# Macaron block on one core: another order for the batch-1 projections and fewer, larger fetches of q/k pairs

### Which function is being tuned?

```python
x = x + 0.5 * ffn(layernorm(x))     # 8 experts, the 2 best per token, hidden 512, exact gelu
x = x + attention(layernorm(x))
x = x + 0.5 * ffn(layernorm(x))
```

```python
q = einsum('bnd,hkd->bnhk', x, query_proj)
k = einsum('bnd,hkd->bnhk', x, key_proj)
v = einsum('bnd,hvd->bnhv', x, value_proj)
sim = einsum('bnkh,bmhk->bnhm', q, k)      # the names of q's two last axes are swapped here
attn = softmax(sim * 0.25, axis=1)         # over n, the query tokens
o = einsum('bnhm,bmhv->bnhv', attn, v)
out = einsum('bnhv,dhv->bnd', o, output_proj)
```

### What does the change do?

Three things change, all in the attention.

- *Order in batch 1.* TensorE, ScalarE and VectorE take one q/k unit and two V units in turn, as in batch 0 (units 8 to 15, V16 to V31).
- *Fetch of a pair.* Four transfers of 64 rows of 4 KB instead of eight of 32 rows. The queries' high and low parts are read in one transfer, twice, into every second partition; each of the keys' parts is read in one transfer whose source gives every row twice. The staging of unit 9 moves behind the first pair's transfers.
- *First heads.* TensorE does the scores of heads 0 and 1 after unit 12 and its V units (FIRST = 12). VectorE takes the maxima of heads 0 and 1 after its parts of units 12 and 13, ScalarE their exponentials after its parts of units 13 and 14. Head 2's scores follow after all units.

```diff
         VA, VALL = 16, 2 * NT
         UNITS = [(what, hg, g) for g in range(GR) for what in range(2) for hg in range(2)]
-        PAIR_DMAS = 8
+        PAIR_DMAS = 4
+        FIRST = 12
...
                 cols = slice(b * N, (b + 1) * N)
-                for what, tile in enumerate((qs, ks)):
-                    for part in range(2):
-                        rows = qkd[what, 2 * p:2 * p + 2, :, part, cols].rearrange("h k n -> (h k) n")
-                        for copy in range(2):
-                            block = (2 * part + copy, 2 * copy + part)[what]
-                            sp.dma_start(tile[block:P:4, u, :].bitcast(F32), rows).then_inc(s_pair[u], 16)
+                queries = qkd[0, 2 * p:2 * p + 2, :, :, cols].rearrange("h k s n -> (h k s) n")
+                for copy in range(2):
+                    sp.dma_start(qs[copy:P:2, u, :].bitcast(F32), queries).then_inc(s_pair[u], 16)
+                for part in range(2):
+                    keys = qkd[1, 2 * p:2 * p + 2, :, part, cols].rearrange("h k n -> (h k) n")
+                    sp.dma_start(ks[part:P:2, u, :].bitcast(F32),
+                                 keys.unsqueeze(1).broadcast_to([2 * KD, 2, N])).then_inc(s_pair[u], 16)
...
-            for n in range(HALF + 2):
+            for n in range(HALF + 1):
                 stage(n)
...
             load_pair(0)
-            for n in range(HALF + 2, len(UNITS)):
+            for n in range(HALF + 1, len(UNITS)):
                 stage(n)
...
-            for u in range(8, len(UNITS), 2):
+            for u in range(HALF, len(UNITS)):
                 queries(u)
-                queries(u + 1)
-                values(u + 8)
-                values(u + 9)
-            for unit in range(24, 28):
-                values(unit)
-            pe.wait_ge(n.res, GR)
-            scores([0, 1])
-            values(28)
-            values(29)
+                values(2 * u)
+                values(2 * u + 1)
+                if u == FIRST:
+                    pe.wait_ge(n.res, GR)
+                    scores([0, 1])
             pe.wait_ge(s_qklo, len(UNITS))
             scores([2])
-            values(30)
-            values(31)
             scores([3, 4])
...
-            for n in range(8, len(UNITS), 2):
-                high_part(n)
-                high_part(n + 1)
-                values(n + 8)
-            values(24)
-            values(26)
-            values(28)
-
...
+            for n in range(HALF, len(UNITS)):
+                high_part(n)
+                values(2 * n)
+                if n in (FIRST + 1, FIRST + 2):
+                    exps(n - FIRST - 1)
...
-                exps(u)
-                if u == 0:
-                    values(30)
+                if u >= 2:
+                    exps(u)
...
-            for u in range(8, len(UNITS), 2):
-                low_part(u)
-                low_part(u + 1)
-                values(u + 9)
-            values(25)
-            values(27)
-
...
+            for u in range(HALF, len(UNITS)):
+                low_part(u)
+                values(2 * u + 1)
+                if u in (FIRST, FIRST + 1):
+                    maxima(u - FIRST)
...
-            for u in range(HEADS):
+            inverses(0)
+            for u in range(2, HEADS):
                 maxima(u)
-                if u < 2:
-                    values(29 + 2 * u)
-                if u % 2 == 1 and u >= 3:
+                if u % 2 == 1 and u >= 5:
                     inverses((u - 3) // 2)
```

### Where does the old version spend its time?

One profiled execution on the slowest core, in us unless ns is written; L12 is line 12 of the kernel. 1 busy time (PEld: TensorE's weight loads), 2 busy tenths in 40 slices (PEclk: granted clock), 3 DMA queues, 4 the chain that ended last, 5 costly groups with the idle time before them and its releaser, 6 DMA issues.

```text
span 797.3 us, 11852 instructions
## 1 busy us (share of the span) xinstructions
PE 776.5 (97%) x3638; PEld 467.6 (59%) x3638; DVE 676.5 (85%) x1347; ACT 615.9 (77%) x1018; POOL 201.3 (25%) x262
## 2 busy tenths in 40 slices
PE   7989999999979999999999999999999899999998
PEld 5868888888763333333333332333498688888886
DVE  7878887889747999999999999999647878878786
ACT  4868676676646999999999999999715676767763
POOL 3116523343300111111111112111112037333331
PEclk8999999999998999999999999999999999999999
DMA  6041312110483111111311111110000133202111
GB/s 176 1 162 53 107 54 106 53 53 1 155 287 87 53 54 53 54 54 53 106 54 54 53 54 53 53 54 1 2 1 1 35 128 115 96 8 99 54 53 53
DMA packets 26437, 54.66 MB, mean 69 GB/s; under 512 B 6288, under 2 KB 11792, under 8 KB 24336
## 3 DMA queue, kind: packets, MB, share of 16 engines
q1 hardware_dynamic: 26384, 54.00, 20.4%
HBM read 44.42 MB, written 9.57 MB: 68 GB/s over the span
## 4 chain that ended last, share of the span: by engine, by line
PE 89%; DVE 5%; DMA 2%; ACT 1%; SPq 1%; issue 1%; POOL 0%; DVEq 0%; ACTq 0%
PE ps L930 29%; PE ps L918 10%; PE ps L368 7%; PE ps L369 7%; PE ps L379 7%; PE ps L370 7%; PE ps L380 7%; PE ps L381 7%; PE ps L937 4%; DMA w2raw<-in_w 1%; PE ps L350 1%; DVE hlo L645 1%; ACT ef L1021 1%; DMA xt<-in_x 1%; PE ps L903 1%
## 5 line engine op out<-in xcount | busy, mean ns | idle before, releaser
L1087 DVE TENSOR_SCALAR_CACHE_REDUCE ef<-ps 128x1024 f32<-128x1024 f32 x256 | 307.4, 1214 | 7.9 <-PE ps L918 1.4
L1021 ACT ACTIVATE ef<-ef,nmax 128x1024 f32<-128x1024 f32 x256 | 293.9, 1148 | 8.9 <-DVE ef L1087 2.3
L930 PE MATMUL ps<-ef,vs 128*64 128x512 f32 x1024 | 249.5, 608 | 0.2
L454 ACT ACTIVATE ps<-ps,b_sb 128x512 f32<-128x512 f32 x256 | 169.0, 663 | 94.4 <-PE ps L370 92.5
L645 DVE TENSOR_TENSOR hlo<-ps,hhi 128x512 fp32r<-128x512 f32 x256 | 165.6, 686 | 5.0 <-ACT ps L454 0.7
L930 PEld LDWEIGHTS ps<-ef,vs 128*64 128x64 f32 x1024 | 62.9, 136 | 121.0 <-issue 108.4
L641 DVE CAST hhi<-ps 128x512 fp32r<-128x512 f32 x128 | 87.7, 685 | 53.2 <-ACT ps L454 53.2
L1126 POOL TENSOR_TENSOR vs<-V,rsum 128x128 f32<-128x128 f32 x128 | 51.1, 400 | 303.0 <-DVE rsum L1093 303.0
L501 POOL TENSOR_TENSOR acc<-acc,ysc 128x512 f32<-128x512 f32 x55 | 70.7, 1288 | 150.8 <-DVE ysc L668 150.1
L368 PE MATMUL ps<-xhi,w1lo 128*128 128x512 f32 x256 | 102.8, 402 | 0.7 <-DVE hlo L645 0.7
L379 PE MATMUL ps<-hhi,w2lo 128*128 128x512 f32 x256 | 101.4, 396 | 0.8 <-DVE gT L716 0.8
(11 more groups left out here) (98 smaller groups left out, 674.4 us busy)
## 6 DMA issues: line engine op xcount, KB each, us to landing
gb<-gates SPq DMA_DIRECT2D x16, 1024.0 KB, 4.7
qs<-qk_parts SPq DMA_DIRECT2D x64, 128.0 KB, 2.5
ks<-qk_parts SPq DMA_DIRECT2D x64, 128.0 KB, 2.6
w1raw<-in_w SPq DMA_DIRECT2D x16, 256.0 KB, 4.9
w2raw<-in_w SPq DMA_DIRECT2D x16, 256.0 KB, 5.4
qk_parts<-sthi SPq DMA_DIRECT2D x16, 256.0 KB, 2.5
qk_parts<-stlo SPq DMA_DIRECT2D x16, 256.0 KB, 3.0
xt<-in_x SPq DMA_DIRECT2D x4, 256.0 KB, 4.0
```

The lines of the kernel that those rows point to most:

```text
L454: nc.scalar.activation(bank(mc), bank(mc), ACT.Gelu, bias=b1_sb[:, u, mc:mc + 1]).then_inc(F.gelu, 1)
L930: last = nc.tensor.matmul(bank(6 + half)[x * VD:(x + 1) * VD, :], vs[:, t % VRING, x * VD:(x + 1) * VD], ef[:, (2 * t + x) % ERING, half * ...
L1021: nc.scalar.activation(ef[:, c, :], ef[:, c, :], ACT.Exp, scale=-1.0, bias=nmax[:, c:c + 1], accum_out=esum[:, c:c + 1]).then_inc(s_exp, 1)
L1087: nc.vector.tensor_scalar(ef[:, c, :], bank(slot_bank(u), 2), -1.0, None, ALU.mult, ALU.min, accum_out=nmax[:, c:c + 1]).then_inc(s_max, 1)
```

### How fast was the old version?

| | |
|---|---|
| median of three runs | 797.97 us (797.12 to 799.83) |
| the profiled execution | 799.08 us |
| its span, from first to last instruction | 797.3 us |
| mean granted TensorE clock | 0.989 of 2.4 GHz |
| busy: TensorE, VectorE, ScalarE, GpSimd | 97%, 85%, 77%, 25% |
| pair transfers (qs and ks) | 128 of 128 KB |
| staging transfers (sthi and stlo) | 32 of 256 KB |

### What was predicted before the run?

TensorE was taken to bound the kernel, on the chain of waits for 89% of the span, with two idle holes before the attention loop. Median 797.97 us less 6.4 gave 791.6, range 789.4 to 794.6.

### Faster or slower?

The edit saved 0.72% of the run time.

The changed kernel takes 791.82 us (median of 14 runs, 788.87 to 795.84), the kernel before 798.17 on the same chip (14 runs, 795.86 to 801.51): a ratio of 0.9928, with a 95% interval of 0.9911 to 0.9945, or 6.4 us less. The profiled execution took 790.52 us (span 788.7). In it unit 8 starts at 222.67 us instead of 221.58 (a stretch at low clock near 45 us in this execution, ahead of all that the change touches), so 1.09 us are taken off wherever a time is set beside one of before.

The account below looks back on a forecast made before the run.

Parts of the forecast that it names:

- The sum: Whole kernel: median 797.97 us less the 6.4 us gained before the loop gives 791.6; chance 0.60.
- the 1.64 us of low clock at the loop's start: First loop step: 4.17 us instead of 2.53 at low clock, a loss of 1.64 us left as it is.
- rival 1: Clock at the loop's start: 790.0 us without a low stretch, 793.2 with one more; chance 0.20, half each way.
- rival 3: Pair load: key transfers run on few DMA engines; with two, net 3.7 us lost, 801.7 us; chance 0.05.
- The order: Batch 1 units: rounds of 2.10 us, scores at 232.08, ScalarE not waiting for staging DMAs.
- The load: First pair's fetch: four transfers hold SyncE's queue from 225.1 to 227.6, land by 230.8, before TensorE asks at 232.08.
- The queue, not the data, sets the length: Pair load: 0.63 us of queue per transfer sets its length, DMA engines being only 0.50 busy in the loop.
- Rival 2: Pair load: four transfers hold the queue as long as eight, 5.0 us; about 792.4 us; chance 0.10.
- The weave: Heads 0 and 1 in units 12 to 14: maximum 2 at 241.0 instead of 247.39, first product at 244.1.
- No change (4): Load lands 4.0 to 8.8 us after 232.08, or woven heads delay ScalarE and VectorE equally: about 797 us; chance 0.05.

Follow-up runs that it names:

- e4: Changed kernel with the eight pair transfers of before and without the woven first heads: 793.69 us, ratio 0.9935 to the kernel before.
- e12: Kernel before with 18 matmuls that nothing reads, put ahead of V24 where TensorE stands idle: 796.88 us, ratio 0.9988.
- e1: Kernel before with the four larger pair transfers alone, order of units and first heads as before: 798.20 us, ratio 0.9993.
- e5: Kernel before with four of the first pair's eight transfers early and four behind unit 15's staging: 802.06 us, ratio 1.0041.
- e10: Changed kernel with unit 9's staging back ahead of the first pair's load: 793.71 us, ratio 0.9937 to the kernel before.
- e6: Changed kernel with three transfers a pair, the queries in one whose source gives each row twice: 793.22 us, ratio 0.9925 to the kernel before.
- e2: Changed kernel with the eight pair transfers of before, all else as changed: 791.98 us, ratio 0.9917 to the kernel before.
- e8: Changed kernel with unit 15 right behind unit 14, V31 ahead of the scores of heads 3 and 4: 789.96 us, ratio 0.9897 to the kernel before.
- e9: Changed kernel with unit 15 right behind unit 14, V31 behind the scores of heads 3 and 4: 790.25 us, ratio 0.9898 to the kernel before.
- e3: Changed kernel without the woven first heads, heads 0 and 1 following after all 16 units: 793.20 us, ratio 0.9940 to the kernel before.
- e7: Kernel before with the first pair's load behind all 16 stagings: 802.11 us, ratio 1.0051.
- e11: Kernel before with 18 matmuls that nothing reads, put behind V25: 803.31 us, ratio 1.0064.

### Why was the prediction right?

**The sum.** Forecast 791.6, measured 791.82; the gain forecast for the stage was 6.4, and the two profiled executions differ by 7.0 in it. That the times agree within 0.2 us is in part luck. The stage gave 0.7 us more than the sum has, and the 1.64 us of low clock at the loop's start, which the sum leaves as they are, are there in some of the traces and not in others. At 0.990 the gain is 5.6 us, about the 7.0 of the stage without the 1.2 of low clock behind the first hole. Two small workings don't come out, and neither bears on the result: rival 1's bounds and the scatter give 789.1 to 795.1 and not 789.4 to 794.6, and with four engines the key transfers of rival 3 are 6.9 us less late (half of 13.8) and not 6.7.

**The order.** Right. Rounds of 2.10 us up to unit 12, scores at 233.21 - 1.09 = 232.12 (forecast 232.08), no wait of ScalarE for staging. e4 shows that this alone, with unit 9's staging moved, is 5.1 us of the stage, and e12 that some 1.2 of the old loss was the low clock behind the hole and not idleness. The prediction had both in one difference of times and never priced them apart.

**The load.** Right on the queue (four issues in 2.45 us, forecast 2.5), wrong on what follows. The start, 225.09 where 225.1 was forecast, is luck: unit 7's staging, which was to set it, landed 2.35 us behind its issue and not 3.0, and the load began 0.2 us behind the last issue for unit 8 (225.98 and 226.18). "The queue, not the data, sets the length" is the step that failed. For eight transfers it holds: in the loop they move 200 GB/s where their issues ask for 210. For four it doesn't: e1 halves the queue's time for half a microsecond, and e5 shows the delay going with the data. The landing taken over from the 128 KB transfers, 2.6 to 3.8 us, gave a pair complete by 230.8; the last transfer took 4.6, and the pair came at 232.63 - 1.09 = 231.54, 0.6 us ahead of its use. Unit 9's staging was complete 5.3 us after its first issue, not 3.9. The time was not touched, because the new order leaves room for both; e10 shows how little. The rows that spoke for this were there: a share of 0.72 to 0.88 while the eight were issued. The 0.50 of the loop's window was misread. The window starts with the first issue at 264.92, and in its first 1.1 us no data move:

```profile
264.90:266.00 1.10, 1.10 (x6) 0.35 (x6) 1.10 (x1) 1.10 (x2) 0.00 (x0) 1.00 0.00 0
266.00:271.00 5.00, 5.00 (x26) 1.57 (x24) 4.82 (x11) 4.83 (x9) 0.80 (x2) 1.00 0.67 200
```

So a pair's load alone takes 0.67 of the DMA engines, and half the queue time was not to be had from them. Rival 2 had the right cause, the data, though by way of a longer hold of the queue, which did not come. The Trainium skill, "DMA: Bandwidth & Descriptors", section "Issuing engines are not separate DMA queues", says the issue time is usually small beside the DMA itself. Here it isn't small (0.6 of 2.6 us for a 128 KB transfer), but what the prediction's rival drew from it, that the data set the length of four transfers, is what e1 and e6 show.

**The weave.** Right in its mechanism, mis-sized in ScalarE's chain. Maximum 2 starts at 241.43 - 1.09 = 240.34, forecast 241.0; the first product follows 3.09 us later, forecast 3.08, at 243.43 instead of 244.1. The exponential of head 0 starts within 0.02 us of the forecast (236.06 - 1.09 = 234.97 against 234.99). From there the exponential, a cast and a V copy were priced 1.23 + 0.65 + 0.65 = 2.53 and take 238.15 - 236.06 = 2.09. The 0.65 came from a pair of such instructions, 1.29 us, that TensorE had paced at 0.70 a group; back to back they follow each other after 0.48, as ScalarE's timeline of the changed kernel shows (start, us):

```profile
237.19 0.59 ACT L997 ACTIVATE sthi<-ps 128x512 fp32r<-128x512 f32 x1
237.67 0.60 ACT L991 ACTIVATE V<-ps 128x512 f32<-128x512 f32 x1
238.15 1.15 ACT L1009 ACTIVATE ef<-ef,nmax 128x1024 f32<-128x1024 f32 x1
```

**The rivals.** Key transfers on few DMA engines (3): fell, they land after 3.9 us, and in the loop the step is still 2.53. No change (4): fell. The clock (1): in this execution the first step of the loop has no low stretch, as rival 1 had it. That this is the weave's doing is not shown: the first step was 2.53 us in after, e1, e2, e8, e9 and e12, and 3.84 to 4.27 in before, e3, e4, e5, e6, e7, e10 and e11, one execution each, with no rule that I can read from it. Over all their runs the kernels differ a little in mean granted clock, 0.991 for after and 0.989 for before, and from run to run of one kernel it moves the time by more than that (after: 795.84 us at 0.985, 788.87 to 789.65 at 0.996). This scatter is as large as the gain. At equal clock it is gone but for 0.44 us, so the runs differ in how much of them is at low clock; why that varies stays open.

### What carries over to other kernels?

When a transfer delays those behind it, read the DMA share and the GB/s in the very microseconds of its data before merging its transfers, and set the bytes that the shorter queue would ask for beside them. Here 428 GB/s were asked for and less than 300 came, so the shorter queue only moved the waiting into the DMA engines; what helped was spacing the requests (e4). Take an instruction's price for a chain from a place where it follows another without a gap, not from a place where another engine paced it. Where the time of a run goes with its mean granted clock, compare runs at equal clock: that told parts of 0.5 to 2 us apart which the medians could not. And look where a filler or a wait stands in the trace before an experiment is built around it.

### What did the runs show of the hardware?

A pair of 1 MB as four transfers of 64 rows takes half the queue time of eight (2.45 us against 5.0), but its last byte comes only 0.6 us sooner (6.5 and 7.1 us after the first issue, e2); as three transfers, with 1.9 us of queue, it came later (7.7). A source that gives every row twice is not shown to cost anything, nor to be free: ks with it lands 3.9 us behind its issue and qs without it 3.3, but ks stands behind qs, and in e6, where the queries repeat their rows too, the pair came later. And the staging of a unit, two transfers of 256 KB, is complete 3.5 us after its first issue behind eight transfers and 5.4 behind four (e1); its low part alone lands after 2.9 and 4.8 us, and after 2.35 with no load ahead of it (unit 7, before). The time from issue to landing depends on what is ahead in the DMA engines, and is no property of the transfer.
